# A shorter head, paced early VectorE work and moved turns in a fused attention and expert kernel

## The chip, the cores and the metric

The kernel runs on one core of a Trainium2 chip. The metric is the device time of one execution in microseconds (us); less is better. A core has TensorE (PE in the profile, its weight loads PEld), VectorE (DVE), ScalarE (ACT) and GpSimd (POOL). SyncE (SP) issues most DMA transfers. Each engine runs its own list of instructions in order, and the engines meet at semaphores only. PSUM, where TensorE writes, has 8 banks of 128 x 512 float32 values.

## The reference

The input x is 4 batches of 1024 tokens with 128 features. Both branches start from its layer norm, and both results are added to x.

```
xn  = layernorm(x)
v   = log_map(mu, xn)                 # clip to +-8, then roots and a logarithm per token
q,k = proj_h(v @ Wq.T), proj_h(v @ Wk.T)      # 16 heads of 8; clip to +-5, time = sqrt(1 + sum sp^2 + eps)
at  = softmax((-q0 k0 + q1..7 . k1..7) / sqrt(8))
out = (at @ (v @ Wv.T)) @ Wo.T
attention = project(exp_map(mu, out))
router: logits = xn @ w_router.T over 8 experts, the best 2, weights renormalised
experts: down_e(silu(gate_e(xn)) * up_e(xn)), intermediate width 352, combined by the weights
result = x + attention + experts
```

## The kernel before

Attention is a loop of 256 steps. A batch has four groups of four heads; a group has 16 steps: two halves of the queries (512 columns) by eight blocks of 128 keys. In a step TensorE makes the scores of four heads (line 1204, PSUM banks 0 to 3), ScalarE takes two exponentials of 128x1024 (line 555), and TensorE weighs the values of the step before into bank 4 (line 1215). After each eight steps VectorE copies bank 4 out (`copy_sums`, line 948); the next eight steps' first weighing waits for that copy.

Everything else is fitted around the steps. Results that go through PSUM use lent banks; `psum_uses` writes out all such uses by hand, each with a step and a place. MID is on TensorE between the scores and the weighing of that step, LATE after the weighing. Ahead of step 62 (FFN0 - 4) three banks (5, 6, 7) are lent in turn, from there only bank 7. A use writes its bank on TensorE (`write`) once the bank's last use has been read, and VectorE reads it (`read`) in the same order. The kinds are: vT (transposed v), qkv (the projections of a quarter of a half batch), qkT (transposed q or k), st (q or k stacked for the first group), xT and logits (the router), rank (counts for placing tokens), o (the transposed sums of eight steps), aT and proj (output projection), x and y (the input and the output of an expert tile).

A head stands before step 0: layer norm of batch 0, its log map (roots on ScalarE, `chain_roots`), and q, k and v for both of its half batches (HEAD uses). The steps up to 65 carry, on VectorE, token statistics of batches 2 and 3 (`token_stats`), the sums of squares (`sum_v`), the choice of experts (`choose`), the places of the tokens (`place_tokens`) and the projections of batch 1. They are slices of a generator, `background`, with due steps; a step runs up to three slices, less what else it does, and at least one. GpSimd normalises batches 1 to 3, squares them, runs the rest of the log map (`pool_root` and links), and then scatters the tokens to their experts with 64 indirect DMAs (line 457). SP's list is in order too: stores of q and k (`store_parts`), loads of the stacks of later groups (`load_stack`), the zero fill of the expert input from the tile `zeros`, and then the tiles of the experts (`load_tile`).

From step 66 an expert tile of 256 tokens takes four steps: x at step 66 + 4k (line 1116), three gate and up products in the steps 2, 3 and 4 later (line 1233), y 9 steps later (line 1177). In numbers modulo 4: steps 2 have x, steps 3 have y, steps 0, 1 and 2 have a gate product. There are 39 tiles; the last y stands at step 227. The o of eight steps stands at 8c + 10, which is an x step from step 66 on.

## Time and profile before

| | us |
|---|---|
| median of 3 runs (lowest, highest) | 767.08 (766.42, 770.77) |
| the profiled execution | 769.51 |
| its span | 767.8 |

| engine | busy us | share of the span | instructions |
|---|---|---|---|
| PE | 682.9 | 89% | 4812 |
| DVE | 443.7 | 58% | 1225 |
| ACT | 542.9 | 71% | 660 |
| POOL | 273.4 | 36% | 544 |

The span is the time from the first to the last instruction of the profiled execution. A busy PE is not one at its peak, and a share of busy time is a mean over stages. The first exponential begins at 38.99 us. Later in the text a step begins where its first exponential begins.

### The profile page before, as it was taken

The numbers are of one execution on the slowest core, as the hardware profiler recorded it, in microseconds if no ns is written. First come the engines' busy times: TensorE is split into PE (matmuls) and PEld (weight loads), VectorE is DVE, ScalarE is ACT, GpSimd is POOL, SyncE is SP. The second block draws the span as 40 slices with busy tenths as digits, with TensorE's granted clock in tenths as the row PEclk, the third lists the DMA queues.
The fourth block names the chain that finished last, engine by engine and source line by source line (L and its number), as shares of the span: only waits on it lengthen the run. The fifth ranks groups of instructions, "written<-read, shape, count | busy, mean of one in ns | idle before, by whom it ended". The sixth has DMA issues, their size and how long they took to land.

```text
span 767.8 us, 13185 instructions
## 1 busy us (share of the span) xinstructions
PE 682.9 (89%) x4812; PEld 314.4 (41%) x4812; DVE 443.7 (58%) x1225; ACT 542.9 (71%) x660; POOL 273.4 (36%) x544
## 2 busy tenths in 40 slices
PE   0786878999889999999999999998999999999981
PEld 0333322232234554544555454454455545432221
DVE  5662441444246576776665758667675565714747
ACT  2366686989857776766776777685677778789970
POOL 1045367777201532723521163272451217240000
PEclk9889896999989999999999999999999999999995
DMA  3177101352721314242362242324336214116100
GB/s 123 39 218 288 56 0 56 107 167 67 228 91 44 135 49 141 80 160 89 123 204 64 79 135 84 106 80 160 112 111 211 80 48 137 39 60 243 56 1 27
DMA packets 34415, 82.48 MB, mean 107 GB/s; under 512 B 5900, under 2 KB 11155, under 8 KB 34352
## 3 DMA queue, kind: packets, MB, share of 16 engines
q1 hardware_dynamic: 29376, 72.94, 28.7%
q0 software_dynamic: 4544, 8.44, 3.3%
q8 instruction: 39, 0.64, 0.3%
q10 hardware_dynamic: 432, 0.27, 0.2%
q14 instruction: 24, 0.20, 0.1%
HBM read 49.16 MB, written 33.36 MB: 107 GB/s over the span
## 4 chain that ended last, share of the span: by engine, by line
PE 66%; DVE 15%; ACT 8%; DMA 4%; issue 3%; POOL 2%; SPq 2%; POOLq 0%; DVEq 0%
PE ps L1215 24%; PE ps L1204 13%; PE ps L1233 11%; PE ps L1177 8%; ACT ex L555 7%; PE ps L1116 5%; PE ps L1152 3%; PE ps L1190 1%; SPq L341 1%; DMA expert_in<-w_ex 1%; DMA expert_out<-ys_s,y_at 1%; DVE sq L869 1%; DVE qkT L679 1%; DMA xs_s<-expert_in 1%; DVE qkT L681 1%
## 5 line engine op out<-in xcount | busy, mean ns | idle before, releaser
L555 ACT ACTIVATE ex<-ps 128x1024 f32<-128x1024 f32 x512 | 494.1, 1022 | 181.8 <-PE ps L1204 177.4
L1215 PE MATMUL ps<-ex,vaug 128*9 128x512 f32 x2048 | 274.5, 609 | 5.1 <-DVE osb L948 4.5
L1204 PE MATMUL ps<-qst,kst 32*128 32x512 f32 x1024 | 170.1, 504 | 12.5 <-ACT ex L555 9.0
L1204 PEld LDWEIGHTS ps<-qst,kst 32*128 32x128 f32 x1024 | 68.6, 184 | 233.7 <-ACT ex L555 209.2
L477 POOL DMA_INDIRECT expert_out<-ys_s,y_at x78 | 79.0, 1012 | 201.0 <-DVE ys_s L694 183.6
L1233 PE MATMUL ps<-xs_hi,w_hi 128*128 128x256 f32 (+1 forms) x234 | 77.0, 329 | 0.0
L1177 PE MATMUL ps<-w_ex,hT 128*128 128x128 f32 (+1 forms) x468 | 62.6, 283 | 10.8 <-DVE attn L703 8.3
L963 DVE SCALAR_TENSOR_TENSOR ga<-th,ps 128x256 f32<-128x256 f32 (+1 forms) x117 | 48.5, 415 | 40.5 <-ACT th L565 40.0
L457 POOL DMA_INDIRECT expert_in<-xn_rows,slot x64 | 62.8, 982 | 22.8 <-issue 18.9
L1233 PE MATMUL ps<-xs_hi,w_lo 128*128 128x256 f32 (+1 forms) x234 | 65.7, 281 | 0.0
L1233 PE MATMUL ps<-xs_lo,w_hi 128*128 128x256 f32 (+1 forms) x234 | 65.6, 280 | 0.0
L1177 PEld LDWEIGHTS ps<-w_ex,hT 128*128 128x128 f32 (+1 forms) x468 | 55.1, 191 | 22.3 <-DVE attn L703 14.3
L948 DVE COPY osb<-ps 128x512 f32<-128x512 f32 x32 | 22.1, 691 | 67.8 <-PE ps L1215 67.6
L1215 PEld LDWEIGHTS ps<-ex,vaug 128*9 128x9 f32 x2048 | 30.6, 88 | 56.3 <-issue 33.5
L1233 PEld LDWEIGHTS ps<-xs_hi,w_hi 128*128 128x128 f32 (+1 forms) x234 | 41.7, 178 | 28.6 <-issue 28.4
L966 DVE SCALAR_TENSOR_TENSOR hT<-ga,ps 128x256 f32<-128x256 f32 (+1 forms) x117 | 49.1, 419 | 4.0
L956 DVE TENSOR_TENSOR w_lo<-w_ex,w_hi 128x256 fp32r<-128x256 f32 (+1 forms) x117 | 47.7, 408 | 4.0
L565 ACT ACTIVATE th<-ps 128x256 f32<-128x256 f32 (+1 forms) x117 | 45.3, 387 | 0.0
L470 POOL TENSOR_SCALAR y_at<-xs_s 128x2 uint32<-128x2 f32 x39 | 8.6, 222 | 99.2 <-DMA expert_out<-ys_s,y_at 79.8
L1233 PEld LDWEIGHTS ps<-xs_hi,w_lo 128*128 128x128 f32 (+1 forms) x234 | 42.1, 180 | 0.0
L1233 PEld LDWEIGHTS ps<-xs_lo,w_hi 128*128 128x128 f32 (+1 forms) x234 | 42.1, 180 | 0.0
L954 DVE CAST w_hi<-w_ex 128x256 fp32r<-128x256 f32 (+1 forms) x117 | 35.5, 303 | 0.4
(208 smaller groups left out, 603.4 us busy)
## 6 DMA issues: line engine op xcount, KB each, us to landing
w_ex<-wpack SPq DMA_DIRECT2D x39, 544.0 KB, 3.7
parts<-qkT SPq DMA_DIRECT2D x64, 256.0 KB
kst<-parts SPq DMA_DIRECT2D x12, 512.0 KB, 4.6
qst<-parts SPq DMA_DIRECT2D x12, 512.0 KB, 6.1
xs_s<-expert_in SPq DMA_DIRECT2D x39, 129.0 KB, 3.8
expert_in<-w_ex SPq DMA_DIRECT2D x9, 512.0 KB, 7.5
x_all<-x SPq DMA_DIRECT2D x4, 512.0 KB, 3.4
xn_rows<-expert_out SPq DMA_DIRECT2D x4, 512.0 KB, 6.6
```

What stands on the lines that cost most here:

```text
L457: g.indirect_dma_start(xs_d, bass.IndirectOffsetOnAxis(ap=slot[k][:, t:t + 1], axis=0), xn_rows[:, t, :], None).then_inc(s["scattered"], 16)
L477: g.indirect_dma_start(ys_d, bass.IndirectOffsetOnAxis(ap=y_at[k % TB][:, j:j + 1], axis=0), ys_s[k % YB][:, j, :], None, bounds_check=TOP ...
L555: A(ex[:, st % 2, 2 * hp:2 * hp + 2, :], ps[:, 2 * hp:2 * hp + 2, :], ACT.Exp, scale=DH ** -0.5, bias=SHIFT).then_inc(s["exp_done"], 1)
L565: A(th[0:m, n % 2, :], bank(GU_BANK + n % 2)[0:m, 0:ST], ACT.Tanh, scale=0.5).then_inc(s["tanh_done"], 1)
L956: V.tensor_tensor(w_lo[:, n % 3, :, 0:m], w, w_hi[:, n % 3, :, 0:m].bitcast(F32), ALU.subtract).then_inc(s["w_split"], 1)
L963: V.scalar_tensor_tensor(out=ga[0:m, n % 2], in0=th[0:m, n % 2], scalar=1.0, in1=gu[0:m, 0:ST], op0=ALU.add, op1=ALU.mult).then_inc(s["gat ...
L966: V.scalar_tensor_tensor(out=hT[0:m, n // 3 % 2, n % 3], in0=ga[0:m, n % 2], scalar=0.5, in1=gu[0:m, ST:2 * ST], op0=ALU.mult, op1=ALU.mul ...
L1116: last = nc.tensor.transpose(dst[:, j * P:(j + 1) * P], src[:, j], ident[:])
L1177: last = M(dst[:, j * P:(j + 1) * P], hT[0:m, k % 2, c, j * P:(j + 1) * P], w_ex[k % TB][0:m, 2 * I + c * P:2 * I + (c + 1) * P], start=(c ...
L1204: last = M(ps[:, h, :], kst[n % 2][rows, kb * P:(kb + 1) * P], qst[n % 2][rows, qh * QH:(qh + 1) * QH], start=True, stop=True)
L1215: last = M(bank(O_BANK)[32 * h:32 * h + VA, :], vaug[:, n // GB % 2, kb, at:at + VA], ex[:, st % 2, h, :], start=(kb == 0), stop=(kb == JT ...
L1233: last = M(bank(GU_BANK + n % 2)[0:m, u * ST:(u + 1) * ST], w, xs, start=(i == 0), stop=(i == 2))
```

## The change

In the head, the picks and the clearing of bank 4 come first on VectorE. The load of batch 0 is split between the queues of SP and ScalarE. ScalarE normalises the second half of the rows (Identity with scale and bias), and the squares, the clip and the sums go by halves. Three matmuls of 512 columns into bank 0 (`warm`) run on TensorE after the first link of the log map. Only the first half batch is finished before the first scores: the sum of the second half comes after them, its root (now on VectorE) and times in step 0. Banks 2 and 3 are lent too in the head. ScalarE takes the high part of the first q and the first stacked k from PSUM, and two tiny activations (`spare`) load its tables earlier.

The slices of VectorE up to step 65 become a generator of their own, `early`; each has a due step and a length in us, and a step runs slices while `room` is left, 1.9 us a step less the lengths of the reads. The due steps and the turns of the router, of the projections (QKV_AT) and of the rank move by some steps. The squares of batches 2 and 3 go to `sq` instead of an expert weight tile that the zero fill is read from, so the wait for the zero fill ahead of them goes. The sums `o` move from 8c + 10 to 8c + 12 between steps 66 and 227, and no use is put LATE in a step whose next has a y.

```diff
-QKV_AT = (26, 41)
+QKV_AT = (28, 42)
 STACK_AT = {(1, 2): 4}
 for n in range(2, NG):
-    STACK_AT.update({(n, 2): GSTEPS * (n - 1)} if n % GB else {(n, 0): GSTEPS * (n - 1), (n, 1): GSTEPS * (n - 1) + 12})
+    STACK_AT.update({(n, 2): GSTEPS * (n - 1)} if n % GB else {(n, 0): GSTEPS * (n - 1), (n, 1): GSTEPS * (n - 1) + 14})
 STACK_LOADS = sorted(STACK_AT, key=lambda v: STACK_AT[v])
-RANK_AT = 22
+RANK_AT = 20
...
-    u = [(HEAD, 0, "vT", (hb,)) for hb in range(2)] + [(HEAD, 0, "qkv", (hb, j)) for hb in range(2) for j in range(HJ)]
-    u += [(HEAD, 0, "qkT", (0, 1)), (HEAD, 0, "qkT", (0, 0)), (HEAD, 0, "st", (0, 1, 0)), (HEAD, 0, "st", (0, 0, 0))]
+    u = [(HEAD, 0, "vT", (0,)), (HEAD, 0, "vT", (1,))] + [(HEAD, 0, "qkv", (0, j)) for j in range(HJ)]
+    u += [(HEAD, 0, "qkv", (1, 0)), (HEAD, 0, "qkv", (1, 1)), (HEAD, 0, "qkT", (0, 1)), (HEAD, 0, "qkT", (0, 0))]
+    u += [(HEAD, 0, "qkv", (1, 2)), (HEAD, 0, "qkv", (1, 3)), (HEAD, 0, "st", (0, 1, 0)), (HEAD, 0, "st", (0, 0, 0))]
...
-    chains = [[(JT * c + 10, "o", (c,)) for c in range(2 * NG - 1)]]
-    chains += [[(0, "qkT", (1, 1)), (1, "qkT", (1, 0)), (2, "st", (0, 1, 1)), (4, "st", (0, 0, 1))]]
+    chains = [[(JT * c + (12 if FFN0 < JT * c + 12 < Y_AT[-1] else 10), "o", (c,)) for c in range(2 * NG - 1)]]
+    chains += [[(2, "qkT", (1, 1)), (2, "qkT", (1, 0)), (3, "st", (0, 1, 1)), (5, "st", (0, 0, 1))]]
     chains += [[(at, "xT", (b, 0)), (at + 1, "logits", (b, 0)), (at + 1, "xT", (b, 1)), (at + 2, "logits", (b, 1))]
-               for b, at in enumerate((2, 5, 9, 12))]
+               for b, at in enumerate((3, 6, 11, 13))]
...
-        at = BSTEPS * (hb // 2) + (60, 68)[hb % 2] if hb < NHB - 2 else 251
+        at = BSTEPS * (hb // 2) + (61, 69)[hb % 2] if hb < NHB - 2 else 251
...
-                place = (place[0], LATE) if place[1] == MID and at >= FFN0 - 4 else (place[0] + 1, MID)
+                late = place[1] == MID and at >= FFN0 - 4 and place[0] + 1 not in Y_AT
+                place = (place[0], LATE) if late else (place[0] + 1, MID)
...
-LENT_BANKS = [(5, 6, 7)[i % 3] if u[0] < FFN0 - 4 else 7 for i, u in enumerate(USES)]
+LENT_BANKS = [(5, 6, 7, 2, 3)[i % 5] if u[0] == HEAD else (5, 6, 7)[i % 3] if u[0] < FFN0 - 4 else 7
+              for i, u in enumerate(USES)]
...
-        vsqs = [w_ex[i][:, 0:S].rearrange("p (j d) -> p j d", d=D) for i in (0, 0, 2, 0)]
+        vsqs = [w_ex[0][:, 0:S].rearrange("p (j d) -> p j d", d=D)] * 2
+        vsqs += [q[:].rearrange("p j n -> p (j n)").rearrange("p (j d) -> p j d", d=D) for q in sq]
...
-            sp.dma_start(x_all[:, 0], x_d[0]).then_inc(s["x_loaded"], 16)
+            sp.dma_start(x_all[:, 0, 0:HJ], x_d[0][:, 0:HJ]).then_inc(s["x_loaded"], 16)
...
-            pool.wait_ge(s["nmr_ready"], 1)
+            def square_v(b):
+                pool.wait_ge(s["clipped"], b + 1)
+                v = v_all[:, b, :, 1:]
+                g.tensor_tensor(vsqs[b][:, :, 1:], v, v, ALU.mult).then_inc(s["vsq_ready"], 1)
+            pool.wait_ge(s["nmr_ready"], 2)
+            pool.wait_ge(s["ss_ready"], 1)
             normalise(1)
-            pool.wait_ge(s["nmr_ready"], 2)
+            square_v(1)
+            pool.wait_ge(s["nmr_ready"], 3)
             normalise(2)
             normalise(3)
-            for b in range(1, B):
-                pool.wait_ge(s["clipped"], b + 1)
-                if b == 2:
-                    pool.wait_ge(s["zero_filled"], 16 * NZERO)
-                if b == 3:
-                    pool.wait_ge(s["ss_ready"], 2)
-                v = v_all[:, b, :, 1:]
-                g.tensor_tensor(vsqs[b][:, :, 1:], v, v, ALU.mult).then_inc(s["vsq_ready"], 1)
+            pool.wait_ge(s["qkss_ready"], 2)
+            square_v(2)
+            square_v(3)
...
+            act.dma_start(x_all[:, 0, HJ:JT], x_d[0][:, HJ:JT]).then_inc(s["x_half"], 16)
...
-            act.wait_ge(s["clipped"], 1)
-            A(vsqs[0][:, :, 1:], v_all[:, 0, :, 1:], ACT.Square).then_inc(s["vsq_ready"], 1)
+            act.wait_ge(s["nmr_ready"], 1)
+            for t in range(HJ, JT):
+                last = A(xn[:, t], x_all[:, 0, t], ACT.Identity, scale=number("rstd", t, t + 1), bias=nmr[:, t:t + 1])
+            last.then_inc(s["x0_others"], 1)
+            for half in range(2):
+                t = slice(half * HJ, (half + 1) * HJ)
+                if half:
+                    act.wait_ge(s["clipped"], 1)
+                else:
+                    act.wait_ge(s["x0_normal"], 2)
+                A(vsqs[0][:, t, 1:], v_all[:, 0, t, 1:], ACT.Square).then_inc(s["v0sq_ready"], 1)
...
+            A(spare[:, 0:1], number("sd", 0, 1), ACT.Sqrt)
...
-            for hb in range(2):
-                for j in range(HJ):
-                    i = PLACE["qkv", (hb, j)]
-                    act.wait_ge(s["lent_read"], i + 1)
-                    A(vaug[:, 0, hb * HJ + j].rearrange("p (h c) -> p h c", c=VA)[:, :, 0:DH],
-                      bank(LENT_BANKS[i])[:, 2 * D:3 * D].rearrange("p (h c) -> p h c", c=DH), ACT.Copy
-                      ).then_inc(s["v_copied"], 1)
-                A(sq[hb][:], qk[hb][:], ACT.Square).then_inc(s["qksq_ready"], 1)
+            copy_v(0, 0)
+            copy_v(0, 1)
+            square_half(0, 0)
+            copy_v(0, 2)
+            act.wait_ge(s["lent_read"], PLACE["qkv", (0, 3)] + 1)
+            square_half(0, 1)
+            act.wait_ge(s["qkss_ready"], 1)
+            A(qss[0][:], qss[0][:], ACT.Sqrt, bias=1.0 + EPS).then_inc(s["q0_ready"], 1)
+            copy_v(0, 3)
             act.wait_ge(s["mv_ready"], 2)
             A(number("sd", JT, 2 * JT), mv[:, JT:2 * JT, 1], ACT.Sqrt, bias=LN_EPS).then_inc(s["sd_ready"], 1)
-            for hb in range(2):
-                act.wait_ge(s["qkss_ready"], hb + 1)
-                A(qss[hb][:], qss[hb][:], ACT.Sqrt, bias=1.0 + EPS).then_inc(s["q0_ready"], 1)
+            A(spare[:, 1:2], number("sd", 0, 1), ACT.Exp)
+            copy_v(1, 0)
+            i = PLACE["qkT", (0, 0)]
+            act.wait_ge(s["lent_written"], i + 1)
+            A(qkT[:, 0, 0, 0, 0:QH], bank(LENT_BANKS[i]), ACT.Copy).then_inc(s["q_high"], 1)
+            copy_v(1, 1)
+            square_half(1, 0)
+            i = PLACE["st", (0, 1, 0)]
+            act.wait_ge(s["lent_written"], i + 1)
+            A(kst[0][:, 0:QH], bank(LENT_BANKS[i]), ACT.Copy).then_inc(s["kst_first"], 1)
+            copy_v(1, 2)
+            copy_v(1, 3)
+            square_half(1, 1)
...
-                if st == 26:
+                if st == 28:
...
+            for _ in token_stats(0):
+                pass
+            dve.wait_ge(s["sd_ready"], 1)
+            V.reciprocal(number("rstd")[:, 0:JT], number("sd")[:, 0:JT]).then_inc(s["rstd_ready"], 1)
+            means_of_rows(0, 1)
+            v0 = tiles(v_all[:])
+            for t in range(HJ):
+                last = V.tensor_scalar(xn[:, t], tiles(x_all[:])[:, t], mv[:, t, 0:1], number("rstd")[:, t:t + 1],
+                                       ALU.subtract, ALU.mult)
+            last.then_inc(s["x0_normal"], 1)
+            dve.wait_ge(s["x0_normal"], 1)
+            V.tensor_scalar(v0[:, 0:HJ], xn[:, 0:HJ], 8.0, -8.0, ALU.min, ALU.max).then_inc(s["x0_normal"], 1)
+            dve.wait_ge(s["x0_others"], 1)
+            V.tensor_scalar(v0[:, HJ:JT], xn[:, HJ:JT], 8.0, -8.0, ALU.min, ALU.max).then_inc(s["clipped"], 1)
+            dve.wait_ge(s["v0sq_ready"], 1)
+            V.tensor_reduce(number("ss")[:, 0:HJ], vsqs[0][:, 0:HJ, 1:], AX.X, ALU.add)
+            dve.wait_ge(s["v0sq_ready"], 2)
+            V.tensor_reduce(number("ss")[:, HJ:JT], vsqs[0][:, HJ:JT, 1:], AX.X, ALU.add).then_inc(s["ss_ready"], 1)
             C = {n: number(n)[:, 0:JT] for n in col}
...
+            stats_1 = token_stats(1)
+            next(stats_1)
+            next(stats_1)
             dve.wait_ge(s["ln_ready"], 1)
             log_map_last(C)
             scale_v(0)
             scale_v(1)
             read("vT", (0,))
-            token_stats(1)
+            next(stats_1)
             read("vT", (1,))
-            for hb in range(2):
-                for j in range(HJ):
-                    read("qkv", (hb, j))
+            read("qkv", (0, 0))
+            next(stats_1)
+            read("qkv", (0, 1))
+            read("qkv", (0, 2))
+            read("qkv", (0, 3))
+            for _ in stats_1:
+                pass
             sums(0)
-            sums(1)
+            read("qkv", (1, 0))
             times(0)
-            V.reciprocal(number("rstd")[:, JT:2 * JT], number("sd")[:, JT:2 * JT]).then_inc(s["rstd_ready"], 1)
+            read("qkv", (1, 1))
             read("qkT", (0, 1))
             read("qkT", (0, 0))
-            times(1)
+            read("qkv", (1, 2))
+            read("qkv", (1, 3))
             read("st", (0, 1, 0))
             read("st", (0, 0, 0))
-            V.memset(bank(O_BANK), 0.0).then_inc(s["o_free"], 1)
+            dve.wait_ge(s["sd_ready"], 2)
+            V.reciprocal(number("rstd")[:, JT:2 * JT], number("sd")[:, JT:2 * JT]).then_inc(s["rstd_ready"], 1)
             means_of_rows(1, 2)
+            sums(1)
...
-                yield at + 31
+                yield at + 29
...
+            def early():
+                yield -1, 0.6
+                dve.wait_ge(s["qkss_ready"], 2)
+                for _ in dve_root_parts(lambda ins: ins.then_inc(s["q0_ready"], 1), qss[1][:], qss[1][:], 1.0 + EPS):
+                    yield -1, 0.6
+                yield -1, 0.3
+                times(1)
                 for b in (2, 3):
-                    yield 0
-                    token_stats(b)
-                yield 0
+                    yield 0, 0.4
+                    for _ in token_stats(b):
+                        yield 0, 0.5
+                yield 0, 0.8
                 dve.wait_ge(s["mv_ready"], B)
                 for _ in dve_root_parts(lambda ins: ins.then_inc(s["sd_ready"], 1), number("sd")[:, 2 * JT:NT],
                                         mv[:, 2 * JT:NT, 1], LN_EPS):
-                    yield 0
+                    yield 0, 0.8
                 dve.wait_ge(s["sd_ready"], 3)
                 V.reciprocal(number("rstd")[:, 2 * JT:NT], number("sd")[:, 2 * JT:NT]).then_inc(s["rstd_ready"], 1)
                 means_of_rows(2, B)
-                for b in range(1, B):
-                    yield (0, 9, 10, 13)[b]
-                    sum_v(b)
-                yield 14
+                yield 9, 1.2
+                sum_v(1)
+                yield 15, 0.9
                 for _ in choose():
-                    yield 14
-                yield RANK_AT
+                    yield 15, 1.0
+                yield 18, 1.2
+                sum_v(2)
+                yield 19, 1.2
+                sum_v(3)
+                yield RANK_AT, 0.7
                 for _ in place_tokens():
-                    yield RANK_AT
-                yield 27
+                    yield RANK_AT, 1.0
+                yield 28, 1.3
                 dve.wait_ge(s["log_ready"], 1)
                 C = {n: number(n)[:, JT:NT] for n in col}
                 link(V.tensor_scalar(C["dne"], C["dn"], EPS, None, ALU.add))
                 link(V.reciprocal(C["rec"], C["dne"]))
                 dve.wait_ge(s["ln_ready"], 2)
                 log_map_last(C)
-                yield 28
+                yield 29, 0.9
                 scale_v(2)
-                yield 31
+                yield 31, 0.8
                 expert_weights()
-                yield from projection(2)
-                yield 41
+                for at in projection(2):
+                    yield at, 1.2
...
+                yield 42, 0.9
                 scale_v(3)
-                yield from projection(3)
+                for at in projection(3):
...
+            length = dict(qkT=1.4, xT=0.7, logits=0.2, st=0.7, qkv=0.75, vT=0.7, o=0.6, rank=0.8, aT=0.7, proj=0.7)
+            first_work, work = early(), background()
+            first_at, first_us = next(first_work)
             work_at = next(work)
+            room = 2.0
             for st in range(NSTEP):
                 slices = 3 - reads(st - 1, LATE)
                 if st > 1 and st % JT == 1:
                     copy_sums(st // JT - 1)
                     slices -= 1
+                    room -= 0.7
                 if st + 1 in GU_AT:
                     split_weights(GU_AT[st + 1])
                     slices -= 1
                 if st - 1 in GU_AT:
                     gate(GU_AT[st - 1])
                 slices -= reads(st, MID)
-                for _ in range(max(slices, 1)):
-                    if work_at <= st:
-                        work_at = next(work, NSTEP)
+                if st < FFN0:
+                    room = min(room, 0.5) + 1.9 - sum(length[USES[i][2]] for i in USES_AT.get((st, MID), ()))
+                    while first_at <= st and (room > 0.3 or first_at < 0):
+                        room -= first_us
+                        first_at, first_us = next(first_work, (NSTEP, 0.0))
+                else:
+                    for _ in range(max(slices, 1)):
+                        if work_at <= st:
+                            work_at = next(work, NSTEP)
...
+            def warm(n):
+                for _ in range(n):
+                    M(bank(0), ones[:], x_all[:, 0, 0:HJ], start=True, stop=True)
+            pe.wait_ge(s["x_loaded"], 16)
+            pe.wait_ge(s["chain_dve"], 1)
+            warm(3)
             for i in USES_AT[HEAD, 0]:
```

## Rows read from the trace of the kernel before

**Rows 1.** The page's chain that ended last, shares by engine.
```profile
PE 66%; DVE 15%; ACT 8%; DMA 4%; issue 3%; POOL 2%; SPq 2%; POOLq 0%; DVEq 0%
```

**Rows 2.** Windows, line 555 alone: length, ScalarE busy (count), granted TensorE clock, DMA share, GB/s.
```profile
38.99:100.46 61.47, 38.52 (x40) 0.89 0.50 173
70.73:81.96 11.23, 1.94 (x2) 0.74 0.06 22
84.42:87.37 2.95, 1.94 (x2) 1.00 0.00 0
96.53:100.46 3.93, 3.87 (x4) 1.00 0.00 0
100.46:127.79 27.33, 18.59 (x20) 0.80 0.08 25
127.79:210.25 82.46, 71.11 (x74) 0.98 0.43 133
217.62:676.85 459.23, 304.33 (x315) 1.00 0.32 105
```

**Rows 3.** Timeline of the head: start, us, engine, line, operation, tiles, [idle before <-releaser].
```profile
8.09 2.14 DVE L733 TENSOR_SCALAR xn_rows<-x_all,mv,c_rstd 128x128 f32<-128x128 f32 x8
...
12.23 1.21 DVE L630 TENSOR_REDUCE c_ss<-w_ex 128x8 f32<-128x1016 f32 x1
...
20.36 5.06 PE L1152 MATMUL ps<-wqkv_s,rT 128*128 128x384 f32 x8
...
25.26 3.08 PE L1152 MATMUL ps<-wqkv_s,osb 128*128 128x384 f32 x8
...
30.07 1.28 ACT L548 ACT_TABLE_LOAD   x1
...
31.80 0.23 DVE L723 COPY qk<-qss 128x64 f32<-128x64 f32 x1 [0.63 <-ACT qss L551]
...
38.99 1.94 ACT L555 ACTIVATE ex<-ps 128x1024 f32<-128x1024 f32 x2 [5.72 <-PE ps L1204]
```

**Rows 4.** Timeline of the early steps: GpSimd's squares and a weighing.
```profile
73.66 3.72 POOL L443 TENSOR_TENSOR w_ex<-v_all 128x1016 f32<-128x1016 f32 x2 [9.31 <-DMA expert_in<-w_ex]
...
95.01 1.04 PE L1215 MATMUL ps<-ex,vaug 128*9 128x512 f32 x8 [0.91 <-DVE osb L948]
```

**Rows 5.** Timeline of GpSimd's log chain; line 457; DMA issues with landing; first tile.
```profile
87.87 0.30 POOL L267 TENSOR_SCALAR rtmp_pool<-c_ss 128x24 f32<-128x24 f32 x1 [10.49 <-DVE c_ss L630]
...
109.41 0.24 POOL L253 TENSOR_TENSOR c_dn<-rtmp_pool 128x24 f32<-128x24 f32 x1
...
L457 POOL DMA_INDIRECT expert_in<-xn_rows,slot x64: 954/964/1354, 113.3 to 196.2; - x64
...
expert_in<-xn_rows,slot POOLq DMA_INDIRECT x64, 2.5
...
206.28 0.36 SPq L345 DMA_DIRECT2D w_ex<-wpack  x1
...
213.33 0.66 PE L1116 MATMUL ps<-ident,xs_s 128*128 128x128 f32 x2 [2.54 <-DMA xs_s<-expert_in]
```

**Rows 6.** Windows, line 555 alone: pairs of steps with o, then others, as rows 2.
```profile
236.24:243.46 7.22, 3.88 (x4) 1.00 0.01 2
...
sum 128.87, ACT 73.70; mean ACT 3.88
...
437.87:443.34 5.47, 3.88 (x4) 1.00 0.01 3
408.85:413.93 5.08, 3.88 (x5) 1.00 0.54 165
433.04:437.87 4.83, 3.88 (x5) 1.00 0.45 146
334.67:339.80 5.13, 1.94 (x3) 1.00 0.95 304
```

**Rows 7.** Waits of TensorE from 225 to 680 us: total us, times, longest.
```profile
PE ps L1177 <- DVE attn L703: 8.3, 19, 0.8
```

82 lines of the change are left out of this document (56 added, 26 removed).

## The prediction

> **What bounds the kernel now.** I read the chain of waits first: PE carries 66% of it, VectorE 15%, ScalarE 8% [rows 1]. Then I counted the exponentials of line 555, two in a step, in windows of the span [rows 2]; that splits the span into stages with different limits. The head ends with the first exponential at 38.99 [rows 3]. Steps 0 to 19 take 61.47 us for forty exponentials that cost 38.52, so ScalarE waits there for 23 us. Steps 20 to 28 take 27.33, steps 29 to 65 take 82.46. Then step 66 waits for the first expert tile, and steps 67 to 223, with the expert matmuls, take 459.23 for 304.33 of exponentials: there PE is the bound, and every PE idle moment is paid in full. What follows step 223 the change leaves as it is.
>
> **Head.** Four terms.
> (a) The eight picks move ahead of the arrival of x, and the first batch's rows are halved between two engines. Before, normalising took 2.14 from 8.09 on and the reduce ended at 13.44 (12.23 + 1.21) [rows 3]. After: the same 8.09, plus 0.2 for the new row of means, 1.1 for four of the eight rows on either engine (2.14/2), 0.4 for half a clip, then half a square, half a square and half a reduce (0.5, 0.5, 0.6, each from half the 1.21 row or below it): 11.4, and 0.3 for the extra hand-overs, 11.7. It saves 1.7. Splitting the load of x in two I cost at nothing: the same bytes arrive over the same time.
> (b) Only the first half batch stands before the first scores. Its last QKV matmul ends at 25.42 (20.36 + 5.06), yet its times are set only at 31.80: 6.4 us, in which the second half's four results are read and squared, both sums are taken and a table of 1.28 is loaded [rows 3]. After: half a square 0.5, sum 1.1, root 0.3, one read of the second half 0.4, hand-overs 0.6: 2.9. Saves 3.5. From 31.80 to 38.99 VectorE also does the second half's times and K's copy; ScalarE takes one conversion and K's copy, VectorE gets two QKV reads of 0.4 in exchange: saves 1.
> (c) The first four QKV products take 5.06 for eight matmuls (0.63 apart), the next four 3.08 with waits inside [rows 3]: the durations put the first at TensorE's lower level (1.2 GHz) and the second at its upper (2.4 GHz). If the three warming matmuls bring the upper level forward, about 2 us go.
> (d) The warming costs PE time. 384 columns take 1.26 (5.06/4) at the lower level, so 512 columns take 1.7, three 5.1. They start with the first link after the reduce, some 0.5 after 11.7, and end at 17.3; the transposes could start at 16.7. So 0.6 is lost.
> Sum 1.7 + 3.5 + 1 + 2 - 0.6 = 7.6; the first exponential comes at 31.4. Bounds: 5 (no clock gain, each hand-over dearer) to 10.
> The row for the load of the activation table says 1.28. The Trainium skill (ScalarE: Activation LUTs, "What ACT_TABLE_LOAD costs") adds a drain of about 1.38 to each switch of set; by it (b) would save 1.4 more, but 30.07 + 1.28 leaves only 0.45 to the row at 31.80, with two roots in it, so the trace does not agree, and I stay with the row.
> For (c) the Trainium skill (TensorE: Matmul & The Clock Gate, "What's actually happening") says that the low level is the default and that activity releases it. By that rule the warming works, and (c) is 2; if the level does not rise for it, the head is 2 longer.
>
> **Steps 0 to 19.** After this change a step's length is mostly PE's. Rows: two free steps take 3.93, a step with a transposition and logits 2.95 [rows 2]; a transposition alone lies between, about 2.2, logits alone about 2.45. With the new turns: six free steps 11.8, four with one transposition 8.8, two with logits 4.9, seven with two small uses 20.7, one with both Q/K transposes 2.7: 48.9. On top, stalls that pacing doesn't remove. The choice of experts starts after the last logits, now at step 15 instead of 14, and its slices are longer than their budgets; the copy of the sums behind it (before, weigh waited for it at 95.01 [rows 4]) must come by step 17. Before, step 18 began at 96.53, 9.16 after step 14 at 87.37 [rows 2]; now the same chain starts one step later and step 18 comes 9.16 after step 15, against 6.4 for the three steps: 2.8 late. The second half's root (nine operations on 128 columns) and times (0.23 each [rows 3]) now stand in step 0, some 3.5 us of VectorE, so Q and K of step 4 are late by about 1.5; 0.5 for the second and third normalise on POOL. Together 53.7, against 61.47. The largest thing that goes is the stall of 11.23 at step 11 [rows 2]: POOL waited 9.31 for the zero fill [rows 4], since its squares went into the tile that the zeros come from; now they go elsewhere. Bounds: 49 (no stall) to 60 (the early turns stall as before outside step 11).
> Step 20 then begins at 31.4 + 53.7 = 85.1, before at 100.46: 15.4 earlier.
>
> **What is late next.** The last sum of squares, which starts POOL's log chain, moves from step 14 to step 19. That chain ran from 87.87 to 109.65, 21.8 us [rows 5]. After, it starts about 0.4 before step 20 and ends 21.4 into it. ScalarE is through with step 28 at 18.9 (one step with the rank 2.95, six free, one of 2.2, and the two exponentials): the Ln placed there waits 2.5, two table loads of 1.28 and the Ln follow, and step 29 begins 24.2 after step 20, against 27.33 [rows 2]. If POOL's chain is shorter, the Ln costs its 2.8 alone, as before. POOL's scatter stands behind the same chain. Its 64 issues run from 113.3 to 196.2, and an issue lands 2.5 later [rows 5]: 85.4. Before, SP issued the first tile load only at 206.28, held by the stack loads ahead of it, so the scatter had some 6.5 us in hand. After: scatter from step 20 + 21.8, 85.4 to its last landing, 1.1 to SP's issue (an estimate, SP's gap ahead of 206.28), then the tile. From 206.28 to the first transposes at 213.33 took 7.05 with two stack loads just ahead; these are over earlier now, I take 4.2 (bounds 3.5 to 7). So X of tile 0 stands at step 20 + 112.5 = 197.6. PE would be there at step 20 + 24.2 + 82.46 = 106.7: it now waits some 6 us, and the scatter sets the time. Gain up to here: 213.33 - 197.6 = 15.7.
>
> **Steps 67 to 223.** One lent bank is left there. Before, the transposes of the sums went LATE into the step of X; the next step's Y needs the same bank and waits until VectorE has read the sums: 8.3 us in 19 waits, and that is only the wait itself [rows 7]. In windows of two steps (X and Y), the nineteen with such a turn take 128.87 together; a quiet pair takes 5.47 [rows 6]. So a turn costs (128.87 - 19 x 5.47)/19 = 1.31. After, it stands as MID in the next tile's first gate step, with Y long read. The nearest row: a transposition of the same shape (aT) in that place makes the pair 5.08 against 4.83 [rows 6], 0.25, since the step behind it has slack. VectorE is in no one's way there: its split for the next step is ahead of the read. I take 0.4 (bounds 0.25 to 0.8). Saves 19 x 0.9 = 17.3. The rule that nothing goes LATE ahead of a Y also moves the four proj turns behind Y: each loses its wait, about 0.45, 1.8 in all. QKV turns of batches 2 and 3 keep their PE time; the pair of Q/K transposes keeps its serial reads (the 5.13 step [rows 6] moves by one). The sums at step 66 go from there: 1.0. Together 20.1; bounds 8 and 26.
> SP gets the stores of Q and K one step later in each batch; the tile load behind them is delayed by at most 1 us of the three steps that it has.
>
> **The sum.** 15.7 + 20.1 = 35.8 off the profiled execution of 769.51 (span 767.8 and 1.7 around it): 733.7. That execution lies 2.4 above the median of the runs, 767.08; off the median, 731.3. I forecast 731. Its own range: 718 to 743.
>
> **Rivals.**
> 1. The early steps give nothing but the head and part of the long stall, since VectorE's work is the same and pacing only shifts it: steps 0 to 19 at 60, X at 203.9, 6.3 less gained: 738. For it: 23 us of waits against a VectorE that was already busy half the time. Against: the 11.23 stall has one cause, and it is gone.
> 2. The turn of the sums costs the same 1.3 wherever it stands, because PE is full there and VectorE reads in order: 17.3 less: 748. For it: PE's own time for four transposes is about half a microsecond. Against: the 0.25 row of aT.
> 3. Slower: the sums in their new place behave like the step at 334.67, where three uses of the one bank follow each other through VectorE and a step of some 2.4 (half of 4.83) takes 5.13 [rows 6]. Each turn then costs 2.8 instead of 1.31: 19 x 1.49 = 28.3 the wrong way, against 18.5 gained elsewhere (15.7, 1.8 and 1.0): 9.8 slower, 777. It decides from 2.3 a turn on (1.31 + 18.5/19). For it: VectorE serves its reads strictly in order, and a step behind a Y has the longest queue. Against: only one use stands there.
> 4. Rivals 1 and 2 together, and a clock that does not rise for the warming: 731 + 6.3 + 17.3 + 2 = 757.
>
> **How the numbers follow.** Forecast 0.62, rival 1 0.14, rival 2 0.14, rival 4 0.06, rival 3 0.04. Under 0.5% (about 4 us) nothing can be told from no change. Faster 0.94 (all but rival 3 and a third of rival 4, which its bounds carry to no change: 0.02), same 0.02, slower 0.04. Outside the range 718 to 750 lie rivals 3 and 4 and the ends of the bounds on either side, two tenths in all.
>
> **What would show it.** First exponential near 31.4; no idle of POOL for the zero fill; a ScalarE wait for POOL's chain ahead of the Ln at step 28; the first scatter issue near 107 and PE waiting some 6 us for the first expert tile; no wait of Y for the sums, and the nineteen former pairs near 5.5. It is wrong if the expert stage (459.23) shortens by less than 10, or if step 20 begins after 92.

## The result, and the profile after

The changed kernel takes 748.19 us in the median of six runs (745.97 to 753.33); the kernel before, run beside it, takes 768.38 (766.24 to 771.54). The ratio is 0.9765, with a 95% interval from 0.9738 to 0.9792: some 18 us gained (20.2 by the medians), where 36 were forecast, and the forecast of 731 lies below every run, as does the upper end of its own range, 743. The profiled execution took 750.38 with a span of 748.3, against 769.51 and 767.8, so the spans differ by 19.5.

The page's chain that ended last, by engine, where [rows 1] had 2% for POOL:

```profile
PE 64%; POOL 14%; DVE 10%; issue 5%; ACT 4%; DMA 2%; SPq 0%; POOLq 0%; DVEq 0%
```

The chain now runs through POOL's scatter: what had been in hand before sets the time. The windows, by the exponentials as in [rows 2] (length, ScalarE busy, granted TensorE clock, DMA share, GB/s):

```profile
28.80:89.78 60.98, 38.52 (x40) 0.83 0.51 179
28.80:45.52 16.72, 7.73 (x9) 0.50 0.57 187
45.52:79.55 34.03, 25.08 (x26) 1.00 0.63 227
79.55:89.78 10.23, 5.71 (x7) 0.83 0.01 5
112.28:196.18 83.90, 70.75 (x74) 0.96 0.41 122
210.29:657.33 447.04, 304.38 (x315) 0.99 0.33 108
```

Steps 0 to 19 are hardly shorter than before (60.98 against 61.47), although the stall of 11.23 at step 11 is gone: steps 0 to 3 alone take 16.72, all at the lower clock (0.50, 1.2 GHz). The stage of the experts is 12.2 shorter.

The timeline of the head (start, us, engine, line, operation, tiles, what ended the idle time before), against [rows 3]:

```profile
10.64 0.68 DVE L821 TENSOR_REDUCE c_ss<-w_ex 128x4 f32<-128x508 f32 x1
...
11.91 4.30 PE L1359 MATMUL ps<-x_all,ones 128*128 128x512 f32 x6 [11.91 <-DVE c_z L290]
...
17.65 2.85 PE L1272 MATMUL ps<-wqkv_s,rT 128*128 128x384 f32 x8
...
23.12 0.23 DVE L785 COPY qk<-qss 128x64 f32<-128x64 f32 x1
...
28.80 2.94 ACT L598 ACTIVATE ex<-ps 128x1024 f32<-128x1024 f32 x3 [0.60 <-PE ps L1324]
```

The reduce ends 2.1 earlier, the times are set 8.7 earlier, the first exponential starts 10.2 earlier. Then the timeline of steps 0 to 3, three engines together:

```profile
28.59 3.66 POOL L424 TENSOR_SCALAR xn_rows<-x_all,c_rstd,nmr 128x128 f32<-128x128 f32 x8 [23.86 <-DVE nmr L674]
30.10 0.45 DVE L277 TENSOR_TENSOR rtmp_dve<-rtmp_dve 128x128 f32<-128x128 f32 x1
33.45 1.88 POOL L440 TENSOR_TENSOR w_ex<-v_all 128x1016 f32<-128x1016 f32 x1
33.55 1.93 DVE L281 TENSOR_TENSOR rtmp_dve<-rtmp_dve 128x128 f32<-128x128 f32 x1
36.54 1.94 PE L1232 MATMUL ps<-ident,qk 128*128 128x128 f32 x8 [2.41 <-DVE qk L786]
41.07 1.94 ACT L598 ACTIVATE ex<-ps 128x1024 f32<-128x1024 f32 x2 [4.96 <-PE ps L1324]
```

VectorE's root of the second half batch runs from 29.51 to 36.13. One of its operations on 128 columns takes 1.93 and ends just behind POOL's square; TensorE waits 2.41 for it, then does the Q/K transposes at the lower clock, and ScalarE waits 4.96.

The log chain, the scatter (min/median/max ns, first and last start) and the first tile, against [rows 5]:

```profile
89.37 0.30 POOL L273 TENSOR_SCALAR rtmp_pool<-c_ss 128x24 f32<-128x24 f32 x1 [15.33 <-DVE c_ss L679]
...
110.74 0.22 ACT L612 ACTIVATE c_ln<-c_a 128x24 f32<-128x24 f32 x1 [0.32 <-POOL c_dn L259]
...
L465 POOL DMA_INDIRECT expert_in<-xn_rows,slot x64: 954/966/1446, 111.3 to 196.1; - x64
...
202.84 0.36 SPq L351 DMA_DIRECT2D w_ex<-wpack  x1
...
207.04 0.66 PE L1232 MATMUL ps<-ident,xs_s 128*128 128x128 f32 x2 [10.46 <-DMA xs_s<-expert_in]
```

POOL stands idle for 15.33 until the last sum of squares; the first scatter starts only 2.0 earlier than before and the first tile stands 6.3 earlier. At last the windows of X and Y, as in [rows 6], and the one wait that [rows 7] named:

```profile
229.98:235.46 5.48, 3.88 (x5) 1.00 0.00 0
294.82:301.14 6.32, 3.88 (x5) 1.00 0.06 11
...
sum 106.92, ACT 73.69; mean ACT 3.88
```

```profile
PE ps L1232 <- DVE attn L762: 2.9, 2, 1.5
```

The same nineteen pairs took 128.87; fifteen of them now last between 5.46 and 5.51, and no Y waits for the sums any more. The two waits that are left stand in steps 108 and 172, ahead of Q/K transposes that go late behind the sums. The turn went from its old place as forecast, yet the stage gave 12.2 and not 19.1.

### The profile page after: what moved, and what is told of

Its sections match the earlier page's. It is cut to its first block, busy times and chain, and to the rows that moved or that the text cites. A ratio compares the mean times of both kernels' runs of the same rounds, so it can differ in the third digit from the quotient of the medians.

```text
span 748.3 us, 13221 instructions
## 1 busy us (share of the span) xinstructions
PE 675.1 (90%) x4818; PEld 312.3 (42%) x4818; DVE 447.8 (60%) x1233; ACT 545.5 (73%) x670; POOL 273.6 (37%) x544
## 4 chain that ended last, share of the span: by engine, by line
PE 64%; POOL 14%; DVE 10%; issue 5%; ACT 4%; DMA 2%; SPq 0%; POOLq 0%; DVEq 0%
PE ps L1335 23%; PE ps L1353 12%; PE ps L1324 12%; POOL expert_in L465 8%; PE ps L1297 7%; PE ps L1232 5%; ACT ex L598 3%; PE ps L1272 2%; POOL rtmp_pool L258 2%; DMA expert_in<-xn_rows,slot 1%; POOL rtmp_pool L259 1%; PE ps L1310 1%; PE ps L1259 1%; DVE qkT L733 1%; DVE qkT L735 1%
## 5 line engine op out<-in xcount | busy, mean ns | idle before, releaser
L1324 PE MATMUL ps<-qst,kst 32*128 32x512 f32 x1024 | 168.2, 506 | 15.1 <-ACT ex L598 12.1
L485 POOL DMA_INDIRECT expert_out<-ys_s,y_at x78 | 81.1, 1040 | 185.7 <-DVE ys_s L753 167.9
L465 POOL DMA_INDIRECT expert_in<-xn_rows,slot x64 | 62.8, 982 | 19.8 <-issue 19.5
L1037 DVE CAST w_hi<-w_ex 128x256 fp32r<-128x256 f32 (+1 forms) x117 | 37.4, 320 | 0.9
```

The costliest lines, as they stand in the source:

```text
L465: g.indirect_dma_start(xs_d, bass.IndirectOffsetOnAxis(ap=slot[k][:, t:t + 1], axis=0), xn_rows[:, t, :], None).then_inc(s["scattered"], 16)
L485: g.indirect_dma_start(ys_d, bass.IndirectOffsetOnAxis(ap=y_at[k % TB][:, j:j + 1], axis=0), ys_s[k % YB][:, j, :], None, bounds_check=TOP ...
L1324: last = M(ps[:, h, :], kst[n % 2][rows, kb * P:(kb + 1) * P], qst[n % 2][rows, qh * QH:(qh + 1) * QH], start=True, stop=True)
```

## The experiments

Lengths in us by stage, from the starts of the exponentials in each profiled execution. "Quiet" is steps 72 to 87, 136 to 151 and 200 to 223; "batches" is steps 88 to 135 and 152 to 199, with the QKV turns of batches 2 and 3. The column sums to the span.

| | before | after | e1 | e2 | e3 | e4 | e5 | e6 | e7 | e8 | e9 |
|---|---|---|---|---|---|---|---|---|---|---|---|
| head | 38.99 | 28.80 | 29.05 | 29.65 | 28.73 | 28.81 | 29.16 | 29.57 | 31.12 | 28.80 | 29.39 |
| 0-3 | 13.76 | 16.72 | 14.16 | 11.52 | 16.76 | 11.13 | 14.32 | 14.44 | 14.54 | 11.11 | 11.30 |
| 4-16 | 40.97 | 34.03 | 34.02 | 34.01 | 34.08 | 34.03 | 34.04 | 34.01 | 34.05 | 33.99 | 34.05 |
| 17-19 | 6.75 | 10.23 | 9.33 | 10.28 | 10.23 | 9.33 | 10.28 | 10.23 | 10.22 | 9.33 | 9.32 |
| 20-65 | 109.79 | 106.39 | 104.71 | 106.26 | 106.43 | 105.11 | 106.35 | 106.42 | 106.47 | 106.26 | 104.87 |
| 66 | 7.37 | 14.10 | 8.67 | 14.49 | 10.51 | 6.83 | 13.61 | 13.06 | 13.28 | 6.89 | 5.33 |
| 67-71 | 13.28 | 14.85 | 13.07 | 13.09 | 13.38 | 13.08 | 12.64 | 13.07 | 13.08 | 13.08 | 15.10 |
| quiet | 154.19 | 147.22 | 147.17 | 147.21 | 147.23 | 147.21 | 153.46 | 147.20 | 147.26 | 149.50 | 149.48 |
| batches | 291.75 | 284.97 | 285.32 | 285.18 | 285.12 | 284.93 | 288.10 | 286.73 | 285.16 | 288.15 | 273.21 |
| 224 on | 90.94 | 90.97 | 91.36 | 90.71 | 90.68 | 90.99 | 90.96 | 90.73 | 91.42 | 90.99 | 91.28 |

**e1, the sums ahead of the choice.**

```diff
-                yield 15, 0.9
-                for _ in choose():
...
-                yield 18, 1.2
+                yield 14, 1.2
                 sum_v(2)
-                yield 19, 1.2
+                yield 15, 1.2
                 sum_v(3)
+                yield 15, 0.9
+                for _ in choose():
```

> The changed kernel with VectorE's sums of the squares of batches 2 and 3 issued ahead of the choice of experts (due at steps 14 and 15) instead of behind it. Theory A, POOL's chain of the logarithm sets the first scatter, and the scatters set the first tile: POOL starts its chain near 78 instead of 89.4, ends it near 99.5 instead of 110.7, the first scatter starts near 100 instead of 111.3, ScalarE's Ln behind step 28 waits for nothing, and step 66 lasts 3 to 6 us instead of 14.1; the time falls by 10 to 14 us, to 734 to 738. Theory B, the transfers behind the last scatter set the first tile: step 67 still begins within 2 us of 210.3 and the time stays at 746 to 750. Theory C, the two sums (2.3 us) make the choice and with it the slots as much later as the chain comes earlier: first scatter 102 to 104, gain 6 to 9.

741.51 us, ratio 0.9679 (0.9657 to 0.97). Timeline, line 465, and the first tile of e1:

```profile
75.39 0.30 POOL L273 TENSOR_SCALAR rtmp_pool<-c_ss 128x24 f32<-128x24 f32 x1 [3.67 <-DVE c_ss L679]
...
L465 POOL DMA_INDIRECT expert_in<-xn_rows,slot x64: 954/964/1686, 98.8 to 182.2; - x64
...
188.44 0.43 SPq L334 DMA_DIRECT2D qst<-parts  x1
189.96 0.36 SPq L351 DMA_DIRECT2D w_ex<-wpack  x1
...
196.69 0.66 PE L1232 MATMUL ps<-ident,xs_s 128*128 128x128 f32 x2 [5.03 <-DMA xs_s<-expert_in]
```

The mechanism is theory A's: chain 14.0 earlier, first scatter 12.5, first tile 10.4 earlier. The size is not: 6.7 us by the medians instead of 10 to 14. The last scatter is issued by 183.2, so the scatter no longer holds the tile; SP's load of it stands right behind the stack loads of step 64 and lands after TensorE has come (step 66 begins at 191.27).

**e2, POOL waits for VectorE's root.**

```diff
             pool.wait_ge(s["ss_ready"], 1)
+            pool.wait_ge(s["q0_ready"], 2)
             normalise(1)
```

> The changed kernel with one wait added: POOL begins to normalise batch 1 only when VectorE's root of the second half batch is done, so that POOL's passes and VectorE's root no longer run side by side. Theory A, the root took 6.6 us instead of some 3.2 because POOL's passes slow VectorE's, its 128 x 128 operations of 0.29 us above all: the root ends near 33 instead of 36.1, steps 0 to 3 take 12.5 to 14 us instead of 16.7, and the time falls by 2 to 4 us, to 744 to 746. Theory B, steps 0 to 3 are long because TensorE works at its lower clock in them and VectorE's slices stand in one file: the root gets shorter but steps 0 to 3 stay at 16 to 17 us, and the time within 1 us. Theory C, POOL's passes now slow the next slices (the statistics of batches 2 and 3) and batch 1 is normalised too late: steps 4 to 16 get longer by what steps 0 to 3 give, time within 1 us or longer.

744.60 us, ratio 0.9716 (0.9692 to 0.9741). Its timeline, and the window of steps 0 to 3 (PE, PEld, DVE, ACT, POOL busy, then clock, DMA share, GB/s):

```profile
32.88 0.29 DVE L281 TENSOR_TENSOR rtmp_dve<-rtmp_dve 128x128 f32<-128x128 f32 x1
...
34.04 3.48 POOL L424 TENSOR_SCALAR xn_rows<-x_all,c_rstd,nmr 128x128 f32<-128x128 f32 x8 [29.31 <-DVE qss L256]
34.07 1.25 DVE L649 BATCH_NORM_STATS2 stats<-x_all 128x6 f32<-128x128 f32 x6
```

```profile
29.65:41.17 11.52, 10.28 (x55) 3.97 (x55) 9.21 (x26) 7.73 (x9) 6.39 (x10) 0.70 0.60 198
```

Theory A, and more than it said (12.5 to 14 for steps 0 to 3). The operation of 1.93 is 0.29 again, the root takes 3.4 (30.39 to 33.82) instead of 6.6, and steps 0 to 3 take 11.52. Of the 5.2 that they gave, about 2.8 is the overlap: with the same overlap e1, e5, e6 and e7 take 14.2 to 14.5. The rest is the lower clock in the changed kernel's profiled execution. The time is 3.6 lower by the medians; the interval of this ratio and that of the changed kernel's (from 0.9738) touch, so the reading rests on the rows and not on the time. POOL's passes now run beside the statistics of batch 2, and those keep their time: six take 1.25 here and in the changed kernel without POOL beside them. So what stands beside POOL matters, not that something does. The Trainium skill (SBUF — State Buffer, "SBUF: two separate sides") calls the port pair that VectorE and GpSimd share an exclusive lock, which a VectorE operation wants when it has two inputs in SBUF. The trace agrees: every operation of the root that lost more than 0.05 has two such inputs, and the one of 1.93 ends 0.15 behind POOL's square.

**e3, one stack load behind the first tiles.**

```diff
+STACK_AT[5, 2] = 66
 STACK_LOADS = sorted(STACK_AT, key=lambda v: STACK_AT[v])
```

> The changed kernel with one load moved: SP loads the whole stack of group 5 (2 x 512 KB) at step 66, behind the loads of the first three expert tiles, instead of at step 64, ahead of them. Theory A, the last scatter lands 5.8 us behind its issue because its packets stand behind those of this load: it lands 1 to 3 us behind its issue, SP issues the first tile's load near 199 to 200 instead of 202.8, X of tile 0 comes 3 to 4 us earlier, and the time falls by 3 to 4 us. Theory B, the scatters land late by their own queue of 64: SP's issue stays within 1 us of 202.8 and the time within 1 us of the changed kernel. In both, group 5 is needed at step 80 only.

745.22 us, ratio 0.9718 (0.9694 to 0.9741).

```profile
199.41 0.36 SPq L352 DMA_DIRECT2D w_ex<-wpack  x1
...
203.96 0.40 SPq L335 DMA_DIRECT2D kst<-parts  x1
...
203.50 0.66 PE L1233 MATMUL ps<-ident,xs_s 128*128 128x128 f32 x2 [6.87 <-DMA xs_s<-expert_in]
```

Theory A. The last scatter is issued by 197.1 in both; the tile's load follows it by 2.3 instead of 5.8, and X comes 3.5 earlier (by the time 3.0, again with an interval that touches the changed kernel's).

**e4, the three edits together.**

> The three edits (sums ahead of the choice, POOL's wait for the root, the stack of group 5 loaded behind the first tiles) together. If the first tile is set by step 20, POOL's chain and the scatters one behind the other, and the early steps are lengthened by POOL's passes, the first scatter starts near 97, TensorE waits no more than 2 us for the first tile, and the time is 731 to 736. If the expert tiles wait for something else by then (the second and third tiles, SP's queue behind the stacks), step 66 still lasts over 8 us and the time is 738 to 744.

733.91 us, ratio 0.9579 (0.9557 to 0.96): 14.3 us below the changed kernel, where the three alone gave 6.7, 3.6 and 3.0 by their medians.

```profile
184.68 0.43 SPq L335 DMA_DIRECT2D qst<-parts  x1
...
186.20 0.36 SPq L352 DMA_DIRECT2D w_ex<-wpack  x1
...
191.97 0.66 PE L1234 MATMUL ps<-ident,xs_s 128*128 128x128 f32 x2 [3.18 <-DMA xs_s<-expert_in]
```

Each edit frees a wait of its own: the first scatter starts at 95.6, and the time is where it was expected. TensorE still waits 3.18 for the tile (no more than 2 was expected), now behind the stack load of step 62 (184.68), since the last scatter is issued by 180.3.

**e5, the sums' turn back, and the rule out; e6, only the rule out.**

```diff
-    chains = [[(JT * c + (12 if FFN0 < JT * c + 12 < Y_AT[-1] else 10), "o", (c,)) for c in range(2 * NG - 1)]]
+    chains = [[(JT * c + 10, "o", (c,)) for c in range(2 * NG - 1)]]
...
-                late = place[1] == MID and at >= FFN0 - 4 and place[0] + 1 not in Y_AT
-                place = (place[0], LATE) if late else (place[0] + 1, MID)
+                place = (place[0], LATE) if place[1] == MID and at >= FFN0 - 4 else (place[0] + 1, MID)
```

e6 has the last three lines alone.

> The changed kernel with the turn of the sums (o) back at step 2 of each 8 and the rule that keeps a late turn from standing ahead of a Y taken out again; all else as changed. Theory A, the pair of steps from o's turn and the wait of Y behind it is what the stage of the expert tiles lost before: 8 quiet steps take 21.6 to 22.2 us again instead of 21.06 and steps 67 to 223 take 458 to 462 us instead of 447.0, the time rises by 11 to 15 us. Theory B, of the 12 us that the stage gained some came from elsewhere (the later turns of the projection, the early slices): it rises by 5 to 9 us only.

> The changed kernel with only the rule taken out that keeps a late turn from the step ahead of a Y; o stays at step 4 of each 8. The 8 quiet steps, which have no late turn, stay at 21.06. Theory A, the rule only moves the late turns of the batch phases (steps 88 to 135 and 152 to 199, 142.4 us each) from the step of an X to that of a Y, where each costs 0.6 to 1.1 us as it did before: the two phases change by less than 1.5 us each, either way. Theory B, the rule is what saves there: each phase gets 3 us longer or more, and the time 6 us. Theory C, the rule is what spoils the phases, by pushing the chain of turns into the steps of o and of POOL's square: each gets 2 to 3 us shorter, and the time falls by 4 to 6.

e5: 757.93 us, ratio 0.9899 (0.9864 to 0.9935); e6: 749.27, 0.9802 (0.9745 to 0.9859). In the table e5 loses 6.2 of quiet steps (seven turns: 0.89 each, the forecast said 0.9) but only 3.1 in the batches, where the rule is out too; against e6, which has the rule alone out, the twelve turns there make 1.4. By the stage (454.2) that is theory B of e5, and by the time (9.7 longer) a little beyond its upper end. The rule is worth 1.8 of e6's batches, theory A. The steps of e5 and of the changed kernel side by side show where the rest of the turns' worth goes (from the starts of the exponentials; L: a late turn):

```
step   e5                    changed
 98    3.16 X, L:o           2.50 X
 99    4.10 Y, L:qkv         3.81 Y, L:qkv
100    2.97 qkv              3.60 o, L:qkv
102    2.72 X                3.61 X
108    3.65 qkT              4.87 o, L:qkT
109    4.53 qkT, L:vT        4.84 qkT, L:vT
112    2.98 qkv              3.81 qkv, L:qkv
124    3.14 qkT              3.73 o, L:qkT
```

At its new place o pushes a QKV or Q/K turn into the same step, behind it (100, 108, 124). Step 112 belongs to the rule: e6 has 2.98 there, as e5. Step 102 is longer by 0.89. Just ahead of it the split of the weights meets POOL's square, in the changed kernel:

```profile
304.81 1.89 POOL L420 TENSOR_TENSOR sq<-qk 128x1024 f32<-128x1024 f32 x1 [1.39 <-DVE qk L714]
...
304.84 1.98 DVE L1037 CAST w_hi<-w_ex 128x192 fp32r<-128x192 f32 x1
...
308.05 0.36 PE L1353 MATMUL ps<-xs_hi,w_hi 128*96 128x256 f32 x1 [0.82 <-DVE hT L1049]
```

A split of the same shape takes 0.25 where POOL is idle (e8, at 287.51). The two meet in e5 as well, and in the kernel before (a split of 1.90 at 311.35):

```profile
302.22 1.98 DVE L1036 CAST w_hi<-w_ex 128x192 fp32r<-128x192 f32 x1
```

There it happens in step 100 and costs little, step 102 of e5 being 2.72. In the changed kernel it happens in step 101, and TensorE waits 0.82 for VectorE ahead of the gate product of step 102. It is later because the square waits for the read of the QKV turn that o has put behind itself (the 1.39 in its row).

**e7, no warming matmuls.**

```diff
-            warm(3)
```

> The changed kernel without the three warming matmuls. Theory A (the forecast: they buy the upper clock for the transposes and the first projections, worth 2.0 less 0.6): the first exponential starts 1.0 to 2.0 us later than 28.80, and the time rises by as much. Theory B, VectorE and ScalarE set the end of the head, not TensorE: the first exponential moves by less than 0.5 us. Theory C, the warming is worth more than that since every matmul of the head stands in one chain: it moves by 2.5 us or more.

749.54 us, ratio 0.9802 (0.975 to 0.9855), not to be told from the changed kernel's by the intervals. The head can be told:

```profile
16.27 1.94 PE L1232 MATMUL ps<-ident,v_all 128*128 128x128 f32 x8 [16.27 <-DVE v_all L688]
18.14 4.72 PE L1272 MATMUL ps<-wqkv_s,rT 128*128 128x384 f32 x8
```

The first transposes stand at 16.27, with the warming at 16.21: the warming delays nothing. The transposes take 1.94 instead of 1.32, the first eight products 4.72 instead of 2.85, and the first exponential starts 2.3 later, between theories A and C. The clock column of the profile reads 1.00 in all four stretches, so it is these durations that tell the level. The profiled execution gives it back in steps 0 to 3 and 67 to 71, where the changed kernel's had the lower clock for longer; so what the warming is worth in the time is not shown.

**e8 and e9, every turn in a step of its own, on top of e4.**

```diff
+OWN_AT = ((21, 24, 25, 29, 32, 48, 49), (33, 37, 40, 41, 45, 56, 57))
+SQUARE_AT, ROOT_AT, SCALE_AT, SUM_AT, TIMES_AT = (33, 46), (36, 48), (19, 30), (34, 47), (44, 55)
...
-                late = place[1] == MID and at >= FFN0 - 4 and place[0] + 1 not in Y_AT
+                late = place[1] == MID and at >= Y_AT[-1] and place[0] + 1 not in Y_AT
...
+        if hb > 3:
+            turns = iter(OWN_AT[hb % 2])
+            chains += [[(BSTEPS * (hb // 2 - 1) + next(turns), kind, args) for kind, args in
+                        [("vT", (hb,))] + [("qkv", (hb, j)) for j in range(HJ)] + [("qkT", (hb, 1)), ("qkT", (hb, 0))]]]
+            continue
```

These are e9's numbers; e8 had the Q/K turns of the first half at 40 and 41 and the second half's QKV turns, squares and roots some steps later. Two lines of the edits are not shown: e9's stack load of three steps later, and a wait of POOL's roots (for `x0_ready`) in both. VectorE's slices are merged by their due steps.

> On top of the three edits of e4: the turns of the half batches 4 to 7 (vT, four qkv, two qkT each) and of the projection are put one each into steps that hold neither X, Y nor the sums, so that no turn is late beside another in steps 67 to 221; POOL's squares and roots and VectorE's sums and times of these half batches move with them. Theory A, a turn that shares its step costs 0.6 to 1.1 us and one in a step of its own 0.45 to 0.65: the two batch phases (steps 88 to 135 and 152 to 199) together with steps 72 to 87 and 136 to 151 get 5 to 9 us shorter, and the time is 725 to 729. Theory B, each turn costs its matmuls and evictions wherever it stands: no change, 732 to 735.

> As e8_own_steps, with the waits that spoilt it taken away: in e8 the steps 104 (9.17) and 120 (6.32) waited for VectorE's times, which waited for POOL's root of 9.6 us; here squares, root and times of the second half start earlier (46, 48 and 55 steps into the batch), the times of the first half are due four steps later (44) and its Q/K transposes stand at 48 and 49, with the stack load behind them moved by three steps. Theory A, a turn in a step of its own costs 0.2 to 0.65 us where one that is late beside another costs 0.6 to 1.1: from e8's steps without those two waits, each batch phase of 48 steps takes 133 to 136 us instead of 142.5, with 2 us more in the steps around it, and the time is 718 to 724. Theory B, the waits come back in another place (POOL's root is 9.6 us long, and its stores of the expert rows queue behind it): the phases stay above 140 and the time at 731 or more.

e8: 739.37 us, ratio 0.9633 (0.9594 to 0.9672); e9: 725.25, 0.9468 (0.9441 to 0.9495). The row of e8 that spoilt it, and the window of the first batch phase in the changed kernel, e8 and e9 (exponentials, clock, DMA share, GB/s):

```profile
300.16 0.23 DVE L797 COPY qk<-qss 128x64 f32<-128x64 f32 x1 [6.78 <-POOL qss L269]
```

```profile
267.25:409.69 142.44, 93.06 (x96) 1.00 0.38 122
```

```profile
251.82:395.71 143.89, 93.07 (x96) 0.96 0.37 120
```

```profile
251.74:387.01 135.27, 93.07 (x96) 1.00 0.40 128
```

e8 was slower than e4, against both of its theories, and for one reason: VectorE waited 6.78 for POOL's root of the first half, then again in the second. With these waits mended e9 shows theory A in its steps: a QKV turn in its own step costs 0.42 to 0.67 (e9's steps 88, 89, 93, 101, 104 against e4's empty ones), late behind Y 0.84 (3.81 against 2.97); a Q/K turn in its own step costs 0.2 to 0.5 (steps 112 and 113), late behind o 2.1 (step 108 of e4, 4.87 against 2.77). The two phases get 11.7 shorter than e4's, and the quiet steps pay 2.3 of it back. The second phase (137.9) and the time miss the ranges of theory A by a little: step 182 takes 6.30, of which TensorE waits 2.43 for an expert tile's load, and steps 67 to 71 had the lower clock. e9 is the fastest kernel here, 41.7 us below the one before.

## Why the prediction was half right

It forecast a gain of 35.8 in the profiled execution; 19.5 came. The head gave more than was forecast. Three steps failed: the early steps' VectorE work, priced without its neighbour; the scatter's landing; and the sentence that the QKV turns would keep their price. Term by term.

**Head: the direction right, the size 2.6 too small.** 28.80 instead of 31.4. (a) saved 2.1, forecast 1.7; (b) and (c) together 6.6 up to the times, forecast 5.5 less 0.6; behind the times 1.5, forecast 1. The 0.6 of (d) did not come: the transposes wait for VectorE's scaled rows anyway. e7 puts the warming at 2.3, forecast 1.4 net. The Trainium skill's rule that was cited there (TensorE: Matmul & The Clock Gate, "What's actually happening") agrees: without the warming the same eight products take 4.72, with it 2.85. The other sentence cited, on the drain with a table load (ScalarE: Activation LUTs, "What ACT_TABLE_LOAD costs"), does not: in the changed kernel a load of 1.28 at 13.24 is followed by its activation at 14.54, 0.02 behind.

**Steps 0 to 19: this step failed.** 60.98 instead of 53.7, 7.3 late. Steps 4 to 16 are sound, and the stall at step 11 went with the zero fill. By the forecast's own rows steps 0 to 3 come to 11.1 (two free steps 3.93, one with both transposes 2.7, one with two small uses 2.95, and 1.5 for the root); they took 16.72. With POOL away, e2 measures 11.52 and e4 11.13. The change moved VectorE's root of 128 columns, two-input operations all but the first two, into the very time at which POOL normalises and squares batch 1. The forecast put root and times at some 3.5, which is about right for them alone (it counted nine operations in the root where there are eleven), and did not ask what would run beside them. Before, POOL's normalising at 38.86 had single-input statistics and reads of PSUM beside it, so no row of it was slow. Of the 5.6 lost there, about 3.2 is the overlap and 2.4 the clock: in the changed kernel and e3 step 3 took 4.45 at 0.50, in e1, e5, e6 and e7, with the same collision, about 2.45, and steps 0 to 3 some 14.3. What decides between the two stays open; one execution of each kernel was profiled. Of the other 1.7, 0.9 is the sums standing between the choice and step 20 (10.23 against e1's 9.33); the last 0.8 no run takes apart.

**The wait for the first tile: right in kind, mis-sized by 4.8.** It was forecast that the log chain would start 0.4 before step 20 and take 21.8, that the scatter would follow it and TensorE wait; the chain started 0.4 before it and took 21.3, the first scatter came at step 20 + 21.5 (forecast 21.8). The term "85.4 to its last landing, 1.1 to SP's issue" failed: 91.5 from the first scatter to SP's load, 5.0 more. Its 2.5 for a landing was the median of 64 in a kernel where the stack loads went out after the scatter. Even there the last six were no such landings; this is the line of the kernel before for 190 to 205:

```profile
DMA to landing us min/median/max: 2.3/4.5/4.7
```

With steps 62 to 64 earlier than before, two stacks are loaded while the last scatters are under way; that is 3.1 of the 5.0, and e3 takes 1 MB of the loads away and 3.5 us go. The other 1.9 is lost half way, where POOL waits until its first 32 scatters have landed, in the kernel before and in the changed one:

```profile
155.47 0.41 POOL L461 TENSOR_SCALAR xn_rows<-xn_rows 128x32 f32<-128x32 f32 x1 [1.40 <-DMA expert_in<-xn_rows,slot]
```

```profile
155.67 0.36 POOL L469 TENSOR_SCALAR xn_rows<-xn_rows 128x32 f32<-128x32 f32 x1 [3.37 <-DMA expert_in<-xn_rows,slot]
```

In the changed kernel SP issues eight stores of Q and K from 149.58 on, beside these landings. In e1 and e4, where the scatters come before the stores, the wait is 1.4 again. The 4.2 for the tile was exact, by an estimate and so in part by luck; the Ln's wait was 0.32 instead of 2.5. X came at step 20 + 117.3 instead of 112.5, with step 20 itself 4.7 late: 9.4 of the miss.

**Steps 67 to 223: the term of the turn right, one sentence wrong.** The turn at its new place costs 0.45, forecast 0.4, and in quiet steps it saved 0.89 a time. What failed is "QKV turns of batches 2 and 3 keep their PE time". By the forecast's terms the batches had to give 12.6 (twelve turns by 0.9, four projections by 0.45); they gave 6.8. The lent bank has one turn a step: the step that o takes was a QKV or Q/K turn's, which goes late behind o or Y, and since that turn is read later, POOL's square holds up the weights' split at a point where TensorE has to wait for it. e9 gives the turns free steps and gets 11.7 back, more than the 5.8, as late turns had cost the kernel before too. Of the smaller claims, the sums at step 66 saved 1.0 as forecast (from X to step 67 3.25 instead of 4.29); it was the projection's start one step later, not the rule, that took its turns from ahead of Y (in e5, without the rule, they stand behind Y too). Another 1.6 was lost in steps 67 to 71, where the clock was low after the long wait.

5.8 and 1.6 less 0.7 for the quiet steps make 6.7 of 6.9, and with the 9.4 the whole miss of 16.3. About 4 of it, the 2.4 of steps 0 to 3 and the 1.6 here, is the clock of this one execution. Neither of the two signs by which the forecast was to be known as wrong came (12.2 against 10, 89.78 against 92): both were set too far out.

**The rivals.** Rival 1 (early steps give nothing: X at 203.9, 738) came nearest in the early steps, 60 against 60.98, for another reason than the one it gave; the landing then added to it. Rival 2 (the turn of the sums costs the same anywhere, 748) names the measured time by luck and is refuted by the pairs and by e5. Rival 3 (each turn 2.8 at its new place, 777) is refuted by the 0.45, and rival 4's clock that does not rise for the warming by e7.
